# Sums: stores, turned rows and the first layer's part one group later; layers: the store ahead of the next load; index tables first

## What was changed

In the sums stage each engine keeps its loop, but SyncE's three stores, TensorE's `turn_rows` and `own_layer`, and ScalarE's `turned_h` and `put_z` work on the group before the one that they worked on. In the layers SyncE issues the store of group k ahead of the load of group k + 5, instead of behind it. At each layer's start three projections come ahead of the fourth turn. The two index tables are loaded by ScalarE's queue, as its first transfers, under a semaphore of their own, and GpSimd waits for them alone.

```diff
@@ -53,7 +53,7 @@
 WEIGHTED, PLAIN = 0, D + HEADS
 TINY = 1.0e-30
 ROUND = 3
-CONSTS, LAYER_CONSTS, LATER_CONSTS = 6, 2, 10
+CONSTS, LAYER_CONSTS, LATER_CONSTS = 4, 2, 10
 MERGED = 2 * J + 2 * G
 ON_ACT = 2
 GROUPS = NT // G
@@ -148,9 +148,9 @@
         s_order = sem("s_order")
         s_setup = sem("s_setup")
         s_wt = sem("s_wt")
-        s_w0 = sem("s_w0")
         s_bias = sem("s_bias")
         s_wl = sem("s_wl")
+        s_src = sem("s_src")
 
 
         xn, x1n, h0n, h1n, h2n, on = ([sb(f"{n_}{v}", [P, J, D]) for v in range(3)]
@@ -386,7 +386,7 @@
             sp.dma_start(xn[0][:, :, :], unit_rows(x, 0)).then_inc(n_x[0], 16)
             constants(sp, s_const,
                       (w_rows[:, :], W), (headmask[:, :], consts[:, P:P + HEADS]), (att_cols[:, :], att),
-                      (ident[:, :], consts[:, 0:P]), (src_i[:, :], src), (dstg_i[:, :], dst_gather))
+                      (ident[:, :], consts[:, 0:P]))
             for u in range(1, 3):
                 sp.dma_start(xn[u][:, :, :], unit_rows(x, u)).then_inc(n_x[u], 16)
             constants(sp, s_later,
@@ -495,13 +495,14 @@
             def b_step(g, u, i):
                 row_load(at_group(g, u, i, ROUND))
                 same_load(at_group(g, u, i, ROUND + 1))
-                x1_store(at_group(g, u, i, 0))
-                h_store(at_group(g, u, i, -2))
-                z_store(at_group(g, u, i, -4))
+                x1_store(at_group(g, u, i, -1))
+                h_store(at_group(g, u, i, -3))
+                z_store(at_group(g, u, i, -5))
             steps(b_step, ROUND + 1, 0)
-            for g in (GROUPS - 2, GROUPS - 1):
+            x1_store((GROUPS - 1, SLOTS_G - 1, L_TURNS - 1))
+            for g in range(GROUPS - 3, GROUPS):
                 h_store((g, g % SLOTS_G, g // SLOTS_G))
-            for g in range(GROUPS - 4, GROUPS):
+            for g in range(GROUPS - 5, GROUPS):
                 z_store((g, g % SLOTS_G, g // SLOTS_G))
             for u in range(SLOTS_G):
                 sp.wait_ge(b_st[u], 32 * L_TURNS)
@@ -526,12 +527,12 @@
                 e_load(0, g)
             for k in range(LAYERS * GROUPS):
                 l, g = k // GROUPS, k % GROUPS
+                if l < LAYERS - 1:
+                    sp.wait_ge(e_out, k + 1)
+                    sp.dma_start(slot_rows(h_tab[l + 1], g, N), hnew[g % SLOTS_G][:, :, :]).then_inc(e_st[g % SLOTS_G], 16)
                 ahead = k + SLOTS_G - 1
                 if ahead < LAYERS * GROUPS:
                     e_load(ahead // GROUPS, ahead % GROUPS)
-                if l < LAYERS - 1:
-                    sp.wait_ge(e_out, k + 1)
-                    sp.dma_start(slot_rows(h_tab[l + 1], g, N), hnew[g % SLOTS_G][:, :, :]).then_inc(e_st[g % SLOTS_G], 16)
 
         @block.gpsimd
         def _(pool):
@@ -547,7 +548,7 @@
             nc.gpsimd.iota(slot_row[:, :].rearrange("p (g j) -> p g j", j=G), [[G * P, GROUPS], [1, G]], base=N, channel_multiplier=G).then_inc(s_iota, 1)
             pool.wait_ge(s_iota, 2)
             pool.dma_start(place_tab.rearrange("(p c) o -> p (c o)", p=P), place_init[:, :]).then_inc(s_tab, 16)
-            pool.wait_ge(s_const, 16 * CONSTS)
+            pool.wait_ge(s_src, 32)
 
             def gather_rows(rows, table, index, ready):
 
@@ -627,6 +628,7 @@
 
         @block.scalar
         def _(act):
+            constants(act, s_src, (src_i[:, :], src), (dstg_i[:, :], dst_gather))
             constants(act, s_wl, (wl[:, :, :], w_loop.rearrange("l i o -> i l o")),
                       (bias_row[:, :, :], bias.partition_broadcast(P)))
             act.wait_ge(s_setup, 1)
@@ -787,10 +789,10 @@
 
             def b_step(g, u, i):
                 carry(at_group(g, u, i, 0), 1)
-                turned_h(at_group(g, u, i, -3))
+                turned_h(at_group(g, u, i, -4))
                 widen(at_group(g, u, i, 2))
                 carry(at_group(g, u, i, 0), 2)
-                put_z(at_group(g, u, i, -4))
+                put_z(at_group(g, u, i, -5))
                 carry(at_group(g, u, i, 1), 0)
                 norm_root(at_group(g, u, i, -1))
                 norm_relu(at_group(g, u, i, -2))
@@ -849,12 +851,13 @@
                         nc.scalar.copy(msg[j % UG][0:1, :], held).then_inc(e_carry, 1)
                         turned(i, j + 4)
                         first_term(i, j + 3)
-                for j in range(4):
+                for j in range(3):
                     turned(0, j)
                 if l == 0:
                     act.wait_ge(s_coef, COEF_BLOCKS)
                 for j in range(3):
                     first_term(0, j)
+                turned(0, 3)
                 for g in range(2):
                     widen(g)
                 for i in range(L_TURNS):
@@ -879,7 +882,7 @@
                 order.wait()
                 nc.vector.memset(ident0[0:1, 0:1], 0.0)
                 dve.wait_ge(s_wt, 1)
-                nc.vector.tensor_copy(w0[:, :], psum[0][:, 0:W0]).then_inc(s_w0, 1)
+                nc.vector.tensor_copy(w0[:, :], psum[0][:, 0:W0]).then_inc(s_setup, 1)
 
             def bias_piece(k):
 
@@ -1309,7 +1312,7 @@
                 u = unit[0]
                 if in_range(u):
                     if isinstance(u, int) and u == 0:
-                        pe.wait_ge(s_w0, 1)
+                        pe.wait_ge(s_setup, 3)
                     pe.wait_ge(n_ht, u + 1)
                     for j in range(J):
                         last = nc.tensor.matmul(psum[4][:, j * D:(j + 1) * D], hnT[:, j * P:(j + 1) * P], w0[:, 0:D],
@@ -1448,13 +1451,13 @@
             def b_step(g, u, i):
                 segments(at_group(g, u, i, 0), 0)
                 own_terms(at_group(g, u, i, 0), 2)
-                turn_rows(at_group(g, u, i, -3))
+                turn_rows(at_group(g, u, i, -4))
                 segments(at_group(g, u, i, 0), 1)
-                own_layer(at_group(g, u, i, -4))
+                own_layer(at_group(g, u, i, -5))
                 segments(at_group(g, u, i, 0), 2)
                 own_terms(at_group(g, u, i, 1), 0)
                 own_terms(at_group(g, u, i, 1), 1)
-            steps(b_step, 1, 4)
+            steps(b_step, 1, 5)
 
             pe.wait_ge(b_x1, GROUPS)
             for l in range(LAYERS):
@@ -1499,10 +1502,11 @@
                         if l > 0:
                             nc.tensor.matmul(at, pairT[j % UG][:, 0:P], wl[:, l, :], start=True, stop=False)
                         nc.tensor.matmul(at, same[u][:, j % G, :], msg[j % UG][:, :], start=l == 0, stop=True).then_inc(e_seg, 1)
-                for j in range(4):
+                for j in range(3):
                     to_turn(0, j)
                 for j in range(3):
                     project(0, j)
+                to_turn(0, 3)
                 for i in range(L_TURNS):
                     e_body(i)
 
```

## What the kernel has to compute

```python
h = maximum(layernorm(x), 0)
# attention layer, with a loop edge n -> n for every node
p = h @ W.T                                   # 4 heads of 32
alpha = leaky_relu(a_src[src] + a_dst[dst], 0.2)
e = softmax of alpha over the edges of one dst
x = x + segment_sum(p[src] * (e + 1), dst)
h = maximum(layernorm(x), 0)
# three relational layers, 8 relations from 4 bases
for l in range(3):
    W_r = einsum('rb,bio->rio', comb[l], basis[l])
    agg = segment_sum((h @ W_r)[edge_type, src], dst)
    h = relu(agg + h @ w_loop[l] + bias[l]) + h
return x + h
```

## Baseline

| | before |
|---|---|
| median of 3 runs | 2311.97 us |
| the profiled execution | 2320.39 us, span 2318.5 us |
| mean granted TensorE clock | 0.945 |
| PE busy | 1988.5 us, 86% |
| VectorE busy | 1746.6 us, 75% |
| ScalarE busy | 1535.1 us, 66% |
| GpSimd busy | 1575.5 us, 68% |
| DMA moved | 438.22 MB, 189 GB/s |
| chain that ended last | PE 32%, POOL 25%, issue 15%, DMA 11%, DVE 10%, ACT 5% |

### One profiled run, no edit

One profiled execution on the slowest core, in us unless ns is written; L12 is line 12 of the kernel. 1 busy time (PEld: TensorE's weight loads), 2 busy tenths in 40 slices (PEclk: granted clock), 3 DMA queues, 4 the chain that ended last, 5 costly groups with the idle time before them and its releaser, 6 DMA issues.

```text
span 2318.5 us, 45774 instructions
## 1 busy us (share of the span) xinstructions
PE 1988.5 (86%) x10799; PEld 1443.0 (62%) x10799; DVE 1746.6 (75%) x6057; ACT 1535.1 (66%) x4398; POOL 1575.5 (68%) x1591
## 2 busy tenths in 40 slices
PE   4989889989999977898889999799998876777774
PEld 3767777777777865777765555466665544544443
DVE  7978888989989977888868988577776655555543
ACT  4978888888888966777766666466665543433432
POOL 5656666777777777777417777576662777777776
PEclk9999999999999998999989999899999898888887
DMA  5899999999998875888867777355554333333331
GB/s 178 247 213 220 235 237 239 263 255 247 268 253 244 265 208 172 256 263 259 259 223 230 229 219 218 114 147 142 141 142 132 100 89 101 94 103 107 100 100 48
DMA packets 401347, 438.22 MB, mean 189 GB/s; under 512 B 105093, under 2 KB 319678, under 8 KB 401184
## 3 DMA queue, kind: packets, MB, share of 16 engines
q1 hardware_dynamic: 349888, 361.66, 54.2%
q0 software_dynamic: 50752, 74.36, 13.8%
q10 hardware_dynamic: 544, 0.39, 0.1%
HBM read 217.10 MB, written 223.09 MB: 190 GB/s over the span
## 4 chain that ended last, share of the span: by engine, by line
PE 32%; POOL 25%; issue 15%; DMA 11%; DVE 10%; ACT 5%; SPq 1%; POOLq 0%; DVEq 0%; another core or an unknown queue 0%; ACTq 0%
PE banks L1486 15%; POOL hT_all L554 8%; POOL out L560 8%; POOL xg L554 7%; DMA xg<-in_x,dstg_i 4%; PE banks L1501 4%; DVE stats L939 3%; POOL place_tab L560 3%; DMA on<-xd_tab 2%; PE banks L1500 2%; PE banks L1477 2%; DMA hT_all<-h_tab,src_row 2%; PE banks L1297 2%; ACT h0n L636 1%; PE banks L1427 1%
## 5 line engine op out<-in xcount | busy, mean ns | idle before, releaser
L554 POOL DMA_INDIRECT hT_all<-h_tab,src_row x594 | 582.0, 980 | 334.8 <-issue 157.6
L1226 DVE SCALAR_TENSOR_TENSOR msg<-banks,coef,msg 128x128 f32<-128x128 f32 x1782 | 524.9, 343 | 361.1 <-ACT msg L827 356.2
L1486 PE MATMUL banks<-basis_sb,pairT 128*128 128x512 f32 x1188 | 648.6, 630 | 0.7 <-DVE msg L1226 0.7
L827 ACT ACTIVATE msg<-banks,coef 128x128 f32<-128x128 f32 x594 | 218.3, 368 | 289.9 <-PE banks L1486 282.8
L818 ACT COPY pairT<-banks 128x255 f32<-128x255 f32 (+1 forms) x594 | 195.2, 329 | 173.0 <-PE banks L1477 169.2
L554 POOL DMA_INDIRECT xg<-in_x,src_i x198 | 193.6, 978 | 149.6 <-issue 63.8
L1500 PEld LDWEIGHTS banks<-wl,pairT 128*128 128x128 f32 x792 | 160.6, 204 | 213.6 <-issue 141.0
L1501 PEld LDWEIGHTS banks<-msg,same 128*128 128x128 f32 x1188 | 198.1, 199 | 106.7 <-ACT msg L849 54.6
L554 POOL DMA_INDIRECT src_row<-place_tab,src_i x198 | 206.8, 1044 | 69.0 <-issue 65.2
L1501 PE MATMUL banks<-msg,same 128*128 128x128 f32 x1188 | 242.6, 287 | 1.5 <-ACT msg L849 1.5
L560 POOL DMA_INDIRECT place_tab<-slot_row,last_idx x198 | 201.4, 1017 | 60.4 <-issue 58.5
(11 more groups left out here) (168 smaller groups left out, 4387.0 us busy)
## 6 DMA issues: line engine op xcount, KB each, us to landing
l_tab<-e SPq DMA_DIRECT2D x132, 192.0 KB
both<-l_tab SPq DMA_DIRECT2D x66, 384.0 KB
xn<-in_x SPq DMA_DIRECT2D x98, 256.0 KB
h_tab<-h0n SPq DMA_DIRECT2D x98, 256.0 KB
h_tab<-h2n SPq DMA_DIRECT2D x98, 256.0 KB
h_tab<-h1n SPq DMA_DIRECT2D x98, 256.0 KB
out<-on SPq DMA_DIRECT2D x98, 256.0 KB
h_tab<-h0n SPq DMA_DIRECT2D x99, 192.0 KB
```

What stands on the lines that cost most here:

```text
L554: nc.gpsimd.indirect_dma_start(out=rows, out_offset=None, in_=table, in_offset=bass.IndirectOffsetOnAxis(ap=index, axis=0)).then_inc(ready ...
L827: nc.scalar.activation(msg[j % UG][:, :], psum[2 + j % 3][:, 0:D], ACT.Copy, scale=coef[:, l, bass.ds(LG * i + j, 1), 0]).then_inc(e_first, 1)
L1226: nc.vector.scalar_tensor_tensor(out=msg[j % UG][:, :], in0=psum[2 + j % 3][:, b * D:(b + 1) * D], scalar=coef[:, l, bass.ds(LG * i + j, 1 ...
L1486: nc.tensor.matmul(psum[2 + j % 3][:, :], pairT[j % UG][:, P:2 * P], basis_sb[:, l, :], start=True, stop=True)\
```

## Timing with the edit

New time over old: 0.9905, so faster.

The changed kernel took 2288.89 us, the median of nine runs (2278.37 to 2290.72); the kernel before took 2311.62 us in runs beside them. The ratio is 0.9905, with a 95% interval from 0.9884 to 0.9925: 17 to 27 us less. That is 0.95% less, where 2282 us were forecast. The profiled execution of the changed kernel is its fastest, 2278.37 us, and that of the kernel before, 2320.39 us, is slower than all nine runs beside it, so the two profiles lie 42 us apart where the medians lie 23 apart. Stages are therefore compared one by one, across all eight profiles of this study.

The account below looks back on a forecast made before the run. The prediction held that no engine alone paces the sums stage and that order costs the missing time, PE waiting at the transposes. Its terms, -23 - 3 - 2 - 2 = -30 us, gave 2282 us, between 2262 and 2304.

Parts of the forecast that it names:

- the cause given for the gain in the sums stage: Sums stage: PE's queue stands at the transposes until ACT has the rectified rows; PEld alone waited 26.3 + 24.0 us.
- the term of 23 us: Sums stage: rectified rows are long ready one group later, saving about 0.35 us a group, 23 us.
- The later store of the sum: Sums stage: the later x1 store also lets SyncE reach the row load without waiting for the sum; no size given.
- The 0.55 us a group: Sums stage: the chain crosses the transposes, 0.55 us, taken as the wait to be saved before a deduction.
- The 0.2 us a group taken off: Sums stage: some 0.2 us deducted from the 0.55 us for loads that land later under heavier traffic.
- Boundaries of the layers: Layers' ends: with the last store ahead of the next layer's load, 1 to 2 us less at each of two boundaries.
- Three projections ahead of the fourth transpose: Layer starts: projections move up part of a 4.73 us wait, perhaps 1 us in each of the first two layers.
- Index tables loaded first: First stage, bound by DMA: gathers start up to 3 us sooner, of which about 2 us is kept.
- The feared side: Layers: loads issued one group later land too late, 0.4 us in each of 132 groups, 53 us, giving 2335 us.

## Review

### Why the prediction was right, and where its reason was wrong

Forecast were 2282 us, 30 us less, within 2262 to 2304; measured were 2288.89 us, a ratio of 0.9905 (17 to 27 us less). The direction and the range hold, and the 30 us were too many. A gain of over 1% had the larger chance (0.58, against 0.37 for within 1%); the gain was 0.95%, with an interval that reaches to either side of 1%. One step of the reasoning failed: the cause given for the gain in the sums stage, and with it the working of its size.

The main cause of the gain is that stores no longer stand ahead of loads in the sums stage. SyncE held every row load of the stage behind the store of the same step's sum: once VectorE had the sum, SyncE issued three stores (0.33 + 0.43 + 0.45 us) and only then the load of rows that VectorE needs two groups later. The load took about 4.9 us to land, and VectorE 2 to 3 us more to the sum for which it had waited. In the kernel with the turned rows alone one such round took 9.6 us for two groups, 4.80 us each, where TensorE's matmuls one behind the other take 4.26. In the changed kernel, putting the one store of the sum back in its old place brought the stage from 302.2 us to 320.3 and the ratio from 0.9905 to 0.9951.

Beside it stands a second loop, somewhat shorter: TensorE stood at its transposes for the rectified rows, 50.3 us of weight loads' waits in 290 us. The longer loop sets the pace, and opening it uncovers the other. With the three stores alone one group later the stage fell from 321.0 to 309.5 us, with the turned rows alone to 319.1, which is no more than the spread (318.5 to 321.0), with both to 298.5, and with the whole change to 302.2. This second part rests on single profiles: the kernel with the stores alone had a ratio of 0.9961, that with both edits 0.9951, with intervals of 0.002 to 0.003 to either side. The second loop's round was not timed by itself. What is left is TensorE: it was busy for 240.17 of 250 us in the middle of the stage, where it had been busy for 224.96.

Point by point:

- The sums stage was to give 23 us, 0.35 us a group. The profiles show 18.8 us (4.68 to 4.39 us a group, 0.29 each), and 22.5 with the sums edits alone. By the times of the whole kernel it is less: with those edits alone it took about 11 us less by the ratio, 15 by the medians, with an interval of 4 to 18. So the term of 23 us, which the profiles nearly bear out, is too large by the times, and the surplus in the 30 us can lie here whole.
- The attribution of these 23 us failed. All of it was charged to the turned rows, which alone gave no measurable time (ratio 1.0011, 4.65 us a group against 4.64 to 4.68 without them). The later store of the sum, which the prediction named without a number, opened the loop without which the rest is worth nothing.
- The 0.55 us a group from which the term was worked out are the running time of the three transposes, not a wait, and the transposes run after the change as well. That 0.55 less 0.2 comes near the measured 0.29 is luck.
- The step that misled was to take one loop of the chain of waits, the one through the rectified rows, for the only one. SyncE's waits in the same window, 84.9 us for the sum and only 30 waits at the row load, were the sign of the other, and the chain of the kernel before crosses it too, at 1107.69 us: the store's issue, two more issues, the row load, its landing.
- The 0.2 us a group taken off for loads that land later under heavier traffic did not show in the changed kernel: the DMA share rose from 0.82 to 0.88 in the middle of the stage, and the landings of row loads on the chain took 3.89 to 4.68 us in the changed kernel and 4.30 to 5.14 with the sums edits alone, against 3.77 to 5.27 before. With the stores alone, though, they took 4.59 to 6.13 us.
- Boundaries of the layers, where the last store now goes ahead of the next loads, 1 to 2 us each: measured 2.2 and 2.3 us, from the last rows to the next gather.
- Three projections ahead of the fourth transpose at a layer's start, 1 us in each of the first two layers: in the second layer the first projection came 6.0 us after the first gather where it had come 9.3 after it, 3.3 us sooner, and with the boundary this makes up the layer's 5.3 to 5.5. In the first layer it came 2.2 us sooner, but the layer as a whole fell by only 1 to 2 us, boundary included, so the start was given back there; what took it is not shown. The third layer did not gain, though its first projection came 3.8 us sooner after the gather: GpSimd, busy for 397 of 524 us, issues a gather and a scatter for each tile there.
- Index tables loaded first, 2 us: they landed at 1.20 + 3.31 = 4.51 us instead of 7.47, and GpSimd gathered from 4.8 us on instead of 7.7. What that is worth at the end is not resolved (alone 0.9997, interval 0.9972 to 1.0021).
- The feared side, loads of the layers landing too late, did not come: the first two layers are shorter with the edits, and the third (524.7 to 527.1 us with, 522.7 to 526.0 without) can have lost 1 or 2 us, not 53 over the layers.

In the Trainium skill, DMA: Bandwidth & Descriptors, section Issuing engines are not separate DMA queues, it is said that starting transfers from several engines saves only the time on the sequencer, "which is usually small relative to the DMA itself". The trace agrees on the ratio, 0.33 to 0.55 us of issue beside 4.9 us of landing, but three such issues and the load's own, 1.9 us with the gaps, were a fifth of the loop of 9.6 us.

### What to carry to other kernels

When the trace shows an engine waiting for a long total, look for a second loop of the same length before pricing the first: count, in each stage, how often a queue that issues loads stands ready at the load and how often it comes late. A queue in a fixed order should issue what others will need (loads) before it waits to store what is only just being made; here, with six slots to the buffer of the sums, the stores one step later cost nothing that shows. An edit that shows nothing alone may be worth something once the loop beside it is open (309.5 to 298.5 us in this stage's profiles), so parts of one schedule are tested together as well as apart. A stage's length in one profile and the kernel's time over ten runs are two measurements: where they disagree, as 22.5 and 11 to 15 us here, both are told.

### What the runs showed of the hardware that was not expected

A SyncE issue of one 192 KB store took 0.33 to 0.46 us as a rule, but at times 1.43 us (the kernel before, at 1022.67) or 2.31 us (the kernel with the three stores alone one group later, at 1033.53), with the next step's load behind it. The first stage, with the same order of work, took from 868.2 to 883.2 us in five profiles of kernels with the same code for it. A difference of 15 us between two single profiles of this stage can thus be chance. Its DMA share was 0.92 to 0.98 between 400 and 800 us of the kernel before; that the transfers cause the spread is not shown.
